# Low planes formed by GpSimd, with reordered weights and strips, split tap copies, unread matmuls on image data and tokens turned by matmul

### Which function is being tuned?

```python
def _L0_conv_ref(x, ...):                 # x: (8, 96, 56, 56), 3 heads of 32, window 7
    q, k, v = 1x1 convolution of x
    qk = concatenate([q * scale, k])                      # 64 channels a head
    attn = conv(qk, w_dm, padding 3) + b_dm + bias_table  # 7x7, 64 -> 49 logits a pixel
    attn = softmax(attn, over the 49)
    out = sum over 49 of v_window * attn
    return w_proj @ out + b_proj

x = x + _L0_conv_ref(groupnorm(x), ...)
t = tokens of x                                           # 3136 x 96
t = t + linear_attention(layernorm(t)) @ Wff + bff        # 6 heads, no softmax
t = t + ffn(layernorm(t))      # 96 -> 384 -> 96, operands rounded to fp8 (5, 2), sums to fp16
```

### Which lines change?

- The low planes of products 3 to 20 are formed by GpSimd; those of products 0 to 2 stay on VectorE.
- The first half of product 0 stands ahead of the second weights (`w HALF`), the second plane and the mixes for the third weights.
- The tap copies are split between ScalarE (two) and VectorE (one).
- The unread matmuls are 512 columns wide on the high halves of the image's data, 7 before the statistics, 6 after the weight transposes, and 3, 6 and 3 in the seam, in place of 18, 8 and 16 of 256 columns on the identity.
- Strips 0 to 3 are copied during the last head's products, strip 4 after the last probabilities. In the seam both `soft_exp` come before the first `probs`.
- The copies of `prep` go from VectorE to ScalarE.
- In the feed-forward part, the normalised fp8 tokens are formed in two wide operations instead of four small ones, and are turned by a matmul straight from fp8; the conversion to bf16 (`q_bf16`) is gone.

```diff
+QK_POOL = 3
-SLOT = (("ln2_n", 1), ("attn", 0), ("hidden", 2, 0), ("ln2", 0), ("q_bf16", 1), ("hidden", 2, 1),
+SLOT = (("ln2_n", 1), ("attn", 0), ("hidden", 2, 0), ("ln2", 0), ("hidden", 2, 1),
...
-    out = [("spin", 0, 18), ("single",), ("w", ZERO)] + [("raw", 0, n) for n in range(4)]
-    out += [("xf", 0, 0), ("qk", 0, 0), ("comb", HALF), ("w", HALF), ("qk", 0, 1), ("comb", TWO)]
-    early = {(0, 0): [("xf", 0, 1)], (0, 1): [("xf", 0, 2)], (0, 2): [("xf", 0, 3)], (0, 5): [("xf", 1, 0)],
+    out = [("single",), ("w", ZERO)] + [("raw", 0, n) for n in range(4)]
+    out += [("xf", 0, 0), ("qk", 0, 0), ("comb", HALF)]
+    early = {(0, 0): [("w", HALF), ("qk", 0, 1), ("comb", TWO), ("xf", 0, 1)], (0, 1): [("xf", 0, 2)], (0, 2): [("xf", 0, 3)], (0, 5): [("xf", 1, 0)],
...
-            (2, 4): [("strip", 0), ("strip", 1)]}
+            (2, 4): [("strip", t) for t in range(4)]}
...
-    out += [("strip", t) for t in range(2, 5)]
+    out.append(("strip", 4))
...
-    out += [("turn", 1), ("turn", 2), ("spin", 1, 8), ("soft_max", g), ("soft_max", g + 1), ("windows", 1),
-            ("spin", 1, 16), ("soft_exp", g), ("turn", 3), ("probs", g), ("windows", 2), ("soft_exp", g + 1),
-            ("turn", 4), ("windows", 3), ("probs", g + 1), ("turn", 5), ("windows", 4), ("windows", 5)]
+    out += [("turn", 1), ("turn", 2), ("spin", 3), ("soft_max", g), ("soft_max", g + 1), ("spin", 6), ("soft_exp", g),
+            ("soft_exp", g + 1), ("turn", 3), ("spin", 3), ("probs", g), ("windows", 1), ("probs", g + 1),
+            ("windows", 2), ("turn", 4), ("windows", 3), ("turn", 5), ("windows", 4), ("windows", 5)]
...
         @block.gpsimd
...
-                elif 1 < t < STRIPS:
-                    e.wait_ge(al_ok, 2 * UNITS - 4)
+                elif t in (2, 3):
+                    e.wait_ge(conv_ok, NP * (NH - 1) + (1 if t == 2 else 5))
+                elif t == 4:
+                    e.wait_ge(al_ok, 2 * UNITS)
...
+            def qk(h, k):
+                gg = product(h, k)
+                if gg < QK_POOL:
+                    return
+                if gg == QK_POOL:
+                    e.wait_ge(qk_lo, gg)
+                e.wait_ge(qk_hi, gg + 1)
+                if h:
+                    e.wait_ge(conv_ok, gg - NP + 1)
+                e.tensor_tensor(qkl[:, k, :], pl[:, k, :], qkh[:, k, :].bitcast(F32), ALU.subtract).then_inc(qk_lo, 1)
...
         @block.tensor
...
+            def spin(count, bank):
+                for n in range(count):
+                    e.matmul(bank[:, 0:512], x1_high[:, 0:128], x1_high[:, 0:512], start=True, stop=True)
+            def spin_seam(count):
+                e.wait_ge(prep_ok, 11)
+                spin(count, prep_ps)
+            e.wait_ge(x_in0, 16)
+            spin(7, tok1_ps)
             e.wait_ge(const_ok, N_CONST_GN)
...
                 e.transpose(PS[6 + m][0:C, 0:C], s_qkv[:, m, :], ident[0:C, 0:C]).then_inc(wqk_pe, 1)
+            spin(6, tok1_ps)
...
-                e.wait_ge(qb_ok, t + 1)
+                e.wait_ge(q8_ok, t + 1)
                 for k in range(4):
-                    last = e.transpose(token_ps[t % 2][0:C, k * PT // 2:(k + 1) * PT // 2].bitcast(BF16),
-                                       qb[:, k, :], identb[0:PT, 0:PT])
+                    last = e.matmul(xq_bank(t)[:, k, :], q8[:, k, :], identb[0:PT, 0:PT], start=True, stop=True)
...
         @block.scalar
...
-                copy(dst[:, 0:5:4], src[:, 0:5:4]).then_inc(tap_ok, 1)
-                copy(dst[:, 1:4], src[:, 1:4]).then_inc(tap_ok, 1)
-                copy(dst[:, 5:7], src[:, 5:7]).then_inc(tap_ok, 1)
+                copy(tap_dst(0, 5, 4), tap_src(0, 5, 4)).then_inc(tap_ok, 1)
+                copy(tap_dst(5, 7, 1), tap_src(5, 7, 1)).then_inc(tap_ok, 1)
...
-            def q_bf16(t):
-                e.wait_ge(q8_ok, t + 1)
-                e.wait_ge(xq_t, t)
-                copy(qb[:, :, :], q8[:, :, :]).then_inc(qb_ok, 1)
...
-                copy(xq[t % 2], token_ps[t % 2][0:C, 0:CP // 2].bitcast(BF16)).then_inc(xq_ok, 1)
+                e.activation(xq[t % 2].rearrange("p (k n) -> p k n", k=4), xq_bank(t), ACT.Copy, saturate=False).then_inc(xq_ok, 1)
...
         @block.vector
...
+            def single():
+                e.wait_ge(w_dm_in, 16)
+                e.tensor_copy(tap_dst(1, 4, 1), tap_src(1, 4, 1)).then_inc(tapd_ok, 1)
...
             def qk(h, k):
+                if product(h, k) >= QK_POOL:
+                    return
...
-                normalise(NCH + t, token_ps[t % 2], q8[:, :, :], q8_ok, saturate=False)
+                e.tensor_tensor(zn[:, :, :], bank, tmv[:, n, :, 0].unsqueeze(2).to_broadcast([PT, 4, C]), ALU.subtract)\
+                 .then_inc(zn_ok, 1)
+                e.wait_ge(zn_ok, t + 1)
+                e.wait_ge(xq_t, t)
+                e.tensor_tensor(q8[:, :, :], zn[:, :, :], trs[:, n, :].unsqueeze(2).to_broadcast([PT, 4, C]), ALU.mult,
+                                saturate=False)\
+                 .then_inc(q8_ok, 1)
```

More of the change, by code:

```diff
@@ L250, in build @@
         q8 = sb("q8", [PT, 4, C], F8)
-        qb = sb("qb", [PT, 4, C], BF16)
+        zn = sb("zn", [PT, 4, C])
         h16 = sb("h16", [128, 2, CP], F16)
@@ L259, in build @@
         kv, r_m = (s0[0:C, CA + k * C:CA + (k + 1) * C] for k in (1, 2))
-        xq = [s1[0:C, k * CP // 2:(k + 1) * CP // 2].bitcast(BF16) for k in range(2)]
+        xq = [s1[0:C, k * CP // 4:(k + 1) * CP // 4].bitcast(F8) for k in range(2)]
         y16 = s1[0:C, CP:CP + CP // 2].bitcast(F16)
@@ L285, in build @@
         names = """
-         x_in0 x_in1 w_dm_in w_qk_in w_in const_ok dm_pad_ok wqk_pe wqk_ok wt_pe wch_ok wcl_ok tap_ok ring_ok comb_ok
+         x_in0 x_in1 w_dm_in w_qk_in w_in const_ok dm_pad_ok wqk_pe wqk_ok wt_pe wch_ok wcl_ok tap_ok tapd_ok ring_ok comb_ok
          quant_ok quant_ok2 prep_pe prep_ok bias_ok
@@ L293, in build @@
          gs_ok chain_mm chain_ok
-         attn_mm t1_ok t1_t q8_ok qb_ok xq_t xq_ok
+         attn_mm t1_ok t1_t zn_ok q8_ok xq_t xq_ok
          hid_mm h16_ok h16b_ok h16c_ok h8_ok y_mm y16_ok y16b_ok o_ok out_ok0 out_ok1"""
         S = {n: ctx.enter_context(nc.semaphore(n)) for n in names.split()}
-        (x_in0, x_in1, w_dm_in, w_qk_in, w_in, const_ok, dm_pad_ok, wqk_pe, wqk_ok, wt_pe, wch_ok, wcl_ok, tap_ok, ring_ok, comb_ok,
+        (x_in0, x_in1, w_dm_in, w_qk_in, w_in, const_ok, dm_pad_ok, wqk_pe, wqk_ok, wt_pe, wch_ok, wcl_ok, tap_ok, tapd_ok, ring_ok, comb_ok,
          quant_ok, quant_ok2, prep_pe, prep_ok, bias_ok,
@@ L304, in build @@
          gs_ok, chain_mm, chain_ok,
-         attn_mm, t1_ok, t1_t, q8_ok, qb_ok, xq_t, xq_ok,
+         attn_mm, t1_ok, t1_t, zn_ok, q8_ok, xq_t, xq_ok,
          hid_mm, h16_ok, h16b_ok, h16c_ok, h8_ok, y_mm, y16_ok, y16b_ok, o_ok, out_ok0, out_ok1) = \
@@ L311, in build @@
         xp_v = xp[:, :].rearrange("p (r c) -> p r c", c=WP)
+        x1_high = x1[:, 0:512].bitcast(BF16).rearrange("p (n two) -> p n two", two=2)[:, :, 1]
         x1_rows = x1[:, :].rearrange("p (r c) -> p r c", c=W)
@@ L337, in tap, with tap_src, tap_dst @@
             return s_tap[:, x0:x1, KH:KH * (WIN + 1)]
+        def tap_src(x0, x1, step):
+            return s_raw.rearrange("p (c y x) -> p x y c", y=WIN, x=WIN)[:, x0:x1:step]
+        def tap_dst(x0, x1, step):
+            return s_tap.rearrange("p x (y c) -> p x y c", c=KH)[:, x0:x1:step, 1:WIN + 1, :]
         def mix(n0, n1):
@@ L390, in strip_wait, with xq_bank @@
             e.wait_ge(strip_ok, t + 1)
+        def xq_bank(t):
+            return token_ps[t % 2][0:C, 0:CP].rearrange("p (k n) -> p k n", k=4)
         def run(stages):
@@ L476, in _ @@
             e.tensor_tensor(gdv[:, 3:4], gdv[:, 3:4], mhalf[0:C, 0:1], ALU.pow).then_inc(gn_rs, 1)
-            e.wait_ge(tap_ok, 3)
+            e.wait_ge(tap_ok, 2)
+            e.wait_ge(tapd_ok, 1)
             e.memset(s_ring.rearrange("p k (y c) -> p k y c", c=KH)[:, :, 0:WIN + 2:WIN + 1, :], 0.0).then_inc(ring_ok, 1)
@@ L494, in strip_part @@
                 e.tensor_copy(dst, src).then_inc(strip_ok, 1)
-                if t == 2:
+                if t == 4:
                     const(e.memset(tok[:, :, :, C:CA], 1.0))
@@ L517, in ffn_out @@
                 e.tensor_tensor(xo[:, t % 2, :], x1[:, t * CP:(t + 1) * CP], y16, ALU.add).then_inc(o_ok, 1)
-            run({"strip": strip_part, "tok_t": rstd, "tok_split": tok_split,
+            run({"qk": qk, "strip": strip_part, "tok_t": rstd, "tok_split": tok_split,
                  "ln2": lambda t: rstd(NCH + t), "ffn_out": ffn_out})
@@ L534, in _ @@
                 e.transpose(PS[6 + m][0:C, 0:C], s_qkv[:, m, :], ident[0:C, 0:C]).then_inc(wqk_pe, 1)
+            spin(6, tok1_ps)
             def weights(k):
                 if k in (ZERO, INF):
-                    e.wait_ge(tap_ok, 1 if k == ZERO else 2)
+                    if k == ZERO:
+                        e.wait_ge(tap_ok, 1)
+                    else:
+                        e.wait_ge(tapd_ok, 1)
```

(37 more changed lines are left out.)

### What does the profiler show before the change?

One profiled execution on the slowest core, in us unless ns is written; L12 is line 12 of the kernel. 1 busy time (PEld: TensorE's weight loads), 2 busy tenths in 40 slices (PEclk: granted clock), 3 DMA queues, 4 the chain that ended last, 5 costly groups with the idle time before them and its releaser, 6 DMA issues.

```text
span 312.8 us, 5104 instructions; the slowest of 8 cores (309.4 to 312.8 us)
## 1 busy us (share of the span) xinstructions
PE 248.7 (80%) x1912; PEld 182.3 (58%) x1912; DVE 217.1 (69%) x543; ACT 125.7 (40%) x246; POOL 57.1 (18%) x78
## 2 busy tenths in 40 slices
PE   0492899999998996997998395989999937695461
PEld 0340787667875785885887285678888624342220
DVE  3728789458986789787869657577777642678952
ACT  1282122333424422113131352477666420178982
POOL 8310000000000000000051063023222230225432
PEclk9998599999999999899899655599999995559855
DMA  7600000000000000000000000000000000000111
GB/s 175 137 1 0 2 0 1 2 0 0 2 1 0 2 0 1 2 0 0 2 0 0 0 2 3 0 3 3 2 2 2 3 0 0 0 2 23 45 31 57
DMA packets 3328, 3.98 MB, mean 13 GB/s; under 512 B 2198, under 2 KB 3063, under 8 KB 3255
## 3 DMA queue, kind: packets, MB, share of 16 engines
q1 hardware_dynamic: 3304, 3.66, 4.8%
HBM read 2.45 MB, written 1.20 MB: 12 GB/s over the span
## 4 chain that ended last, share of the span: by engine, by line
PE 53%; DVE 28%; issue 7%; POOL 5%; ACT 3%; DMA 2%; POOLq 0%; SPq 0%; DVEq 0%; ACTq 0%
PE bank L593 20%; PE bank L665 6%; PE bank L694 6%; PE bank L683 5%; PE bank L577 4%; POOL trs L505 3%; PE bank L646 3%; PE bank L549 2%; DVE q L1148 2%; DMA x<-in_x 2%; DVE exw L1108 2%; DVE pl L978 2%; DVE tst L1138 2%; DVE al L1117 2%; DVE qkl L1044 2%
## 5 line engine op out<-in xcount | busy, mean ns | idle before, releaser
L593 PE MATMUL bank<-qkh,wch 128*98 128x392 f32 x156 | 60.9, 391 | 0.0
L593 PE MATMUL bank<-qkh,wcl 128*98 128x392 f32 x156 | 59.2, 380 | 0.0
L593 PE MATMUL bank<-qkl,wch 128*98 128x392 f32 x156 | 59.2, 379 | 0.0
L1122 DVE TENSOR_TENSOR vl<-bank,vh 100x388 f16<-100x388 f32 x49 | 25.1, 557 | 11.5 <-ACT vh L779 11.5
L593 PEld LDWEIGHTS bank<-qkh,wch 128*98 128x98 f32 x156 | 27.1, 173 | 10.3 <-issue 3.8
L593 PEld LDWEIGHTS bank<-qkh,wcl 128*98 128x98 f32 x156 | 27.0, 173 | 6.0
L593 PEld LDWEIGHTS bank<-qkl,wch 128*98 128x98 f32 x156 | 27.1, 174 | 5.0
L485 POOL MEMSET vh<- 100x744 f16 x1 | 0.7, 722 | 139.2 <-DVE qkl L1044 139.2
L835 ACT ACTIVATE ex<-ex 98x392 f32<-98x392 f32 x12 | 6.4, 530 | 44.7 <-DVE ex L1094 44.7
L665 PE MATMUL bank<-ident,strip 97*100 97x97 f32 x196 | 24.2, 274 | 0.0
L779 ACT ACTIVATE vh<-bank 100x388 f16<-100x388 f32 x49 | 21.9, 499 | 2.9 <-PE bank L665 2.5
(11 more groups left out here) (165 smaller groups left out, 512.6 us busy)
## 6 DMA issues: line engine op xcount, KB each, us to landing
x<-in_x SPq DMA_DIRECT2D x2, 588.0 KB, 6.1
out<-xo SPq DMA_DIRECT2D x7, 168.0 KB, 2.1
ah<-in_L_conv_w_dm SPq DMA_DIRECT2D x1, 600.2 KB
ws<-in_L_ffn_W SPq DMA_DIRECT2D x2, 144.0 KB
ws<-in_L_conv_w_qkv SPq DMA_DIRECT2D x1, 108.0 KB
wa<-in_L_attn_Wqkv SPq DMA_DIRECT2D x1, 108.0 KB
ws<-in_L_conv_w_proj SPq DMA_DIRECT2D x1, 36.0 KB
wv<-in_L_conv_w_qkv SPq DMA_DIRECT2D x1, 36.0 KB
```

The lines of the kernel that those rows point to most:

```text
L593: last = e.matmul(conv_bank(gg), wt[:, weight(k, part), y * 2 * NO:(y + 1) * 2 * NO], rhs, start=(part == 0 and y == 0 and term == 0), sto ...
L1122: e.tensor_tensor(vl[:, q % VR, :, 0:CA], win_v(q), vh[:, q % VR, :, 0:CA], ALU.subtract)\
```

### What were the times without the change?

| what | value |
|---|---|
| time, median of 3 | 315.42 us |
| the profiled execution's own time | 314.49 us |
| its span on the slowest core | 312.8 us (the cores: 309.4 to 312.8) |
| TensorE busy | 248.7 us (80%) |
| VectorE busy | 217.1 us (69%) |
| ScalarE busy | 125.7 us (40%) |
| GpSimd busy | 57.1 us (18%) |
| mean granted TensorE clock | 0.862 |

### What was predicted before the run?

TensorE was taken to bound the convolution from 45 to 165 us, waiting elsewhere for chains of the other engines. Gains of 3 (head) + 2 (low planes) + 5 (seam) + 2 (tail) = 12 us gave 303.5 us, range 295 to 312.

### Faster or slower?

New time over old: 0.9714, so faster.

With the change the kernel takes 306.46 us (median of 4 runs, 306.24 to 308.0) against 315.25 us for the kernel before on the same chip (median of 4). The ratio is 0.9714, with a 95% interval of 0.9655 to 0.9773: faster, by 8.8 us. The span of the slowest core is 304.7 us (312.8 before).

A forecast was written before the change was run, and what follows sets the result against it.

The forecast's parts named there:

- the head's 3 us: At the head, most unread matmuls run during the image's statistics and half of product 0 goes earlier: 3 us gained.
- the strips' 2.5 us: In the seam, strips 2 and 3 move into the convolution, away from a 3.20 us pair of VectorE multiplications: 2.5 us gained.
- Moving 18 low planes would bring 2 us: In the product stage, 11.6 us of low planes leave VectorE; TensorE's waits are short, so some 2 us come back.
- GpSimd's own duration would be off the path: In the product stage, each low plane takes about 1.03 us on GpSimd, two products ahead of its use.
- GpSimd would block VectorE's operations with two inputs in SBUF: In the product stage, low planes each stall VectorE 1.03 us, 18.5 us lost for 11.6 freed: 320 us; slower given 0.09.
- The second unit's sums ahead of the probabilities would bring 2.5 us: In the seam, the second unit's sums no longer wait behind the first unit's probabilities: about 2.5 us gained.
- The clock in the seam would fall as before: From 180 to 200 us, the granted clock of 0.50 was expected to fall as before.
- The feed-forward part would gain 2 us: In the tail, a 0.52 us conversion per tile leaves ScalarE and four normalisations become two: 2 us with the drain.

### Why was the prediction right in its total and wrong in its terms?

The forecast was 303.5 us, 295 to 312; measured were 306.46 us, 8.8 us less than before where 12 were forecast. **The main cause of the gain is that TensorE no longer waits for VectorE's queue in the later products**: with the low planes (the low part of each transformed plane of q and k) and the copies of the prepared weights (mostly of the feed-forward part) both put back on VectorE the kernel took 311.21 us, so these two are 4.8 of the 8.8 us. From the end of product 1 to the end of the last one TensorE waits 3.4 us instead of 6.1, and the dips of its clock to 0.91 are gone; the stretch takes 114.0 us instead of 118.2. The new order of the seam, between the last product and the first projections, is 2.6 us (309.06 us with the old one). The feed-forward part is 1.9 us by the trace. The strips, moved, took 2.6 us from one stall, by the trace, and put 3.3 us into another. Together 4.8 + 2.6 + 1.9 + 2.6 - 3.3 = 8.6 us. That the total came within 3.0 us is partly luck: the head's 3 us and the strips' 2.5 us did not come, and the copies, which no term held, made up for some of it. Point by point:

- *The head would bring 3 us: wrong, it brought nothing.* Half of product 0 did start earlier, 28.4 instead of 32.8 us. But its matmuls ran at the low clock for 4.2 us in front of the second weights' transposes, which had been waiting for VectorE until 32.56 us before and now came at 33.6 us. The chain through weights, mixes and planes on VectorE stayed where it was, and the copy of product 1's result started at 48.4 us (48.0 before). I had seen VectorE follow closely and took 3 of 5 us all the same; a chain that ends at the same time gives none. This is read from the traces; the head was not put back in a run of its own.
- *Moving 18 low planes would bring 2 us: the mechanism was right, the size about right for it alone, the step incomplete.* Put back alone they cost 1.3 us (307.71 us, an interval that overlaps that of the change; the last product ends 1.3 us later too). The step left out the copies of the prepared weights, which the same change moved to ScalarE: put back alone they cost 2.9 us (309.34 us). TensorE, VectorE and TensorE again follow one another for each of these eleven weights. In the kernel before, a copy stood in VectorE's queue behind a low plane that waited for ScalarE and behind two operations on probabilities; TensorE waited 2.5 us for it. The short waits were priced by their own length, 2.5 and 2.2 us. But behind them the granted clock was 0.91 over 20 us, on all eight cores at the first of them, and 1.00 with the change: about 18% of the window at the lower of its two levels. With the low planes put back, cores with one such dip took 1.3 us longer over the products than cores without, at equal waits.
- *GpSimd's own duration would be off the path: right.* A plane took 1.20 us undisturbed (the estimate from an addition of similar size was 1.03), 1.26 us in the mean, and TensorE waited for none of those.
- *GpSimd would block VectorE's operations with two inputs in SBUF, given as the way to a slower kernel at 18.5 us lost for 11.6 freed: the mechanism is there, at about 12 us lost on VectorE, and the kernel was not slower for it.* Sixteen multiplications by the softmax's reciprocal sums (`exw`) went from 5.1 to 9.6 us in the product stage, single mixes from 0.62 to 1.50 us, logits from 0.56 to 1.55 us. VectorE's busy time is what it was, 217 us. With the low planes put back alone it was 216.6 us in the mean of the cores, 11.6 of them the planes, so by estimate GpSimd's planes stretched VectorE's other work by 12 us, more than they freed. What failed is the step from there to a slower kernel: VectorE had slack. With the low planes it also lost about 11 us of standing still for ScalarE's high planes in the product stage; TensorE's waits became shorter, and the low planes still gain 1.3 us.
- *The strips' move would bring 2.5 us: wrong, it was given back.* The strips are the widened image rows that GpSimd copies. The `exw` pair fell from 3.20 to 0.64 us, but the copies now ran into the last logits, two operations of which went from 0.56 to 2.2 us on the chain. With the third and fourth strip held until the logits are done the kernel took 303.07 us, 3.4 us less. That one term is as large as the distance from the forecast, 3.0 us. The step that failed was to ask what a transfer leaves and not what it meets. The Trainium skill, SBUF — State Buffer, in its section Who interferes with whom, says that a VectorE instruction with two SBUF inputs contends with a GpSimd instruction that reads SBUF, and that issue order decides who blocks; the trace agrees, with 0.56 against 2.2 us, and reductions and operations on PSUM beside the same copies keep their 0.56 us.
- *The second unit's sums ahead of the probabilities would bring 2.5 us: right*, 2.6 us.
- *The clock in the seam would fall as before: half right.* From 180 to 200 us it was 0.73 on the slowest core instead of 0.50. The seam's twelve matmuls whose result nobody reads are not the main reason: without them it was 0.61 to 0.74 there. They raised the clock from 165 to 180 us, from 0.50 to 0.55 up to 0.62 to 0.85, and cost what they gave: the time without them was 306.34 us, the same.
- *The feed-forward part would gain 2 us: right in size, mostly by the drain.* The two wide operations gained 0.5 us over the seven tiles: the early tiles follow each other in 4.57 us instead of 4.73, but later ones in 4.82, as the second operation reads two operands from SBUF and went from 0.56 to 0.80 us beside GpSimd's last addition. The drain, from the last normalisation to the last matmul, went from 9.0 to 7.5 us, and the conversion to bf16 is gone from ScalarE there. That this conversion is what shortened it was read from the trace and not tried on the chip.

### What carries over to other kernels?

Work moved to an idle engine is priced by what it meets there: list what VectorE does with two operands in SBUF while GpSimd will read SBUF, and put GpSimd's long copies where VectorE reduces or reads PSUM. An engine that nobody waits for long can still be the one to relieve: a short wait in a ping-pong of small copies costs its length and, where the clock dips behind it, 1.3 us more for each dip here. Starting a piece of work earlier is worth nothing if it stands in front of what the chain needs next.

### What did the runs show of the hardware?

- Two strip copies on GpSimd, one behind the other, held up two successive VectorE operations one each: 2.24 and 2.21 us instead of 0.56, and the four copies took 8.00 us together, where two and two apart took 3.70 and 3.69 us.
- A subtraction of 128x465 numbers with both operands in SBUF took 1.20 us on GpSimd and 0.64 us on VectorE. The Trainium skill's GPSIMD Engine Reference, section 4.1 Engine selection, puts GpSimd at about twice VectorE's time for two-input operations; 1.20 to 0.64 agrees.
- A single wait of TensorE of 1.7 or 2.5 us, ending between 122 and 124 us in the product stage, went with a granted clock of 0.91 or less over 20 us on all eight cores; with waits of 0.8 or 1.4 us at that place it was 1.00. A wait of 2.2 us some 20 us later went with such a dip on three of eight cores before the change, on five with the low planes put back. One dip to 0.91 over 20 us cost 1.3 us. Twelve unread matmuls raised the clock of a 15 us window from between 0.50 and 0.55 to between 0.62 and 0.85, and the time stayed the same.
